# Attention recurrence in 64-token chunks, its matmuls as 64x64 tiles in one stretch, its outputs one head pair later

## The edit

- The chunk is 64 tokens, so each group of 128 holds two, with a state between them (`hmid`). The running sum of log decays restarts every 64 tokens and is centred on its 32nd.
- The scores are 64x64 blocks on the diagonal only; mask and masked scores are half as large.
- All matmuls of the recurrence use 64x64 tiles of the array, 4 groups of 16: outputs within the chunk of pair N-3, scores of N-1, products of N-2, outputs from the state of N-3.
- The state is f32; outputs are evacuated one pair later, q has four buffers, and y's normalisation is placed one pair later.

```diff
+            def intra(N):
+
+                if N == 0:
+                    e.wait_ge(evF[5], FU1 // 6)
+                else:
+                    e.wait_ge(a_y, N)
+                e.wait_ge(v_st, N + 1)
+                j = N % NJ
+                for b in range(4):
+                    for c in range(2):
+                        for hh in range(2):
+                            v0 = D * b + 128 * j + 64 * hh
+                            s0 = 256 * hh + 64 * b
+                            i = mm(PY[c][64 * hh:64 * hh + 64, 64 * b:64 * b + 64],
+                                   V[64 * c:64 * c + 64, v0:v0 + 64], st[N % 2][64 * c:64 * c + 64, s0:s0 + 64],
+                                   start=(b == 0), stop=False, tile_position=(64 * c, 64 * hh))
+                i.then_inc(t_yi, 1)
+
             def scores(N):
                 for kind in ("Q", "K"):
                     n = AU[kind, N]
                     e.wait_ge(evA[n % 3], n // 3 + 1)
                 if N == 0:
-                    e.wait_ge(v_zero, 3)
-                else:
-                    e.wait_ge(v_st, 2 * N)
-                qn, kn = q[N % 3], k_[N % 3]
+                    for b in (3, 4):
+                        e.wait_ge(evF[b], FU1 // 6)
+                qn, kn = q[N % 4], k_[N % 3]
                 for b in range(4):
                     for hh in range(2):
-                        r = slice(64 * hh, 64 * hh + 64)
-                        mm(PSS[hh][0:64, 128 * b:128 * b + 128], kn[r, 128 * b:128 * b + 64],
-                           qn[r, 128 * b:128 * b + 128], start=(b == 0), stop=(b == 3), tile_position=(64 * hh, 0))
-                        n = mm(PSS[hh][64:128, 128 * b + 64:128 * b + 128], kn[r, 128 * b + 64:128 * b + 128],
-                               qn[r, 128 * b + 64:128 * b + 128], start=(b == 0), stop=(b == 3),
-                               tile_position=(64 * hh, 64))
-                n.then_inc(t_s, 1)
-
-            def outputs(N):
+                        for c in range(2):
+                            t0 = 128 * b + 64 * c
+                            r = slice(64 * hh, 64 * hh + 64)
+                            i = mm(PX[hh][64 * c:64 * c + 64, 64 * b:64 * b + 64], kn[r, t0:t0 + 64],
+                                   qn[r, t0:t0 + 64], start=(b == 0), stop=(b == 3),
+                                   tile_position=(64 * hh, 64 * c))
+                i.then_inc(t_s, 1)
+
+            def products(N, first):
+
                 a, j = N // NJ, N % NJ
-                e.wait_ge(v_st, 2 * N + 2)
-                if N > 0:
-                    e.wait_ge(a_y, N)
-                else:
-                    e.wait_ge(evF[5], FU1 // 6)
                 if j % 4 == 0:
-
                     n = AU["V", NJ * a + j + 3]
                     e.wait_ge(evA[n % 3], n // 3 + 1)
+                e.wait_ge(s_kt[N % 3], 16 * (N // 3 + 1))
                 for b in range(4):
-                    for hh in range(2):
-                        v0 = D * b + 128 * j + 64 * hh
-                        i = mm(PY[64 * hh:64 * hh + 64, 128 * b:128 * b + 128], V[:, v0:v0 + 64],
-                               st[N % 2][hh][:, 128 * b:128 * b + 128], start=(b == 0), stop=False,
-                               tile_position=(0, 64 * hh))
-                i.then_inc(t_yi, 1)
-                e.wait_ge(s_kt[N % 3], 16 * (N // 3 + 1))
-                if a < NG - 1:
-                    if N > 0:
-                        e.wait_ge(v_h, N)
-                    for b in range(4):
-                        i = mm(PH[:, 128 * b:128 * b + 128], kT[N % 3][:, 128 * b:128 * b + 128],
-                               V[:, D * b + 128 * j:D * b + 128 * j + 128], start=(b == 0), stop=(b == 3))
-                    i.then_inc(t_h, 1)
-                e.wait_ge(v_hp, N + 1)
+                    for c in range(2 if a < NG - 1 else 1):
+                        for hh in range(2):
+                            v0 = D * b + 128 * j + 64 * hh
+                            k0 = 128 * b + 64 * hh
+                            i = mm(PX[c][64 * hh:64 * hh + 64, 256 + 64 * b:256 + 64 * b + 64],
+                                   kT[N % 3][64 * c:64 * c + 64, k0:k0 + 64], V[64 * c:64 * c + 64, v0:v0 + 64],
+                                   start=(first and b == 0), stop=(b == 3), tile_position=(64 * c, 64 * hh))
+                i.then_inc(t_h, 1)
+
+            def from_state(N):
+
                 e.wait_ge(t_yi, N + 1)
+                e.wait_ge(v_hp1, N + 1)
                 for b in range(4):
-                    i = mm(PY[:, 128 * b:128 * b + 128], hp[N % 3][:, 128 * b:128 * b + 128],
-                           q[N % 3][:, 128 * b:128 * b + 128], start=False, stop=(b == 3))
+                    for c in range(2):
+                        for hh in range(2):
+                            t0 = 128 * b + 64 * c
+                            s0 = 256 * c + 64 * b
+                            r = slice(64 * hh, 64 * hh + 64)
+                            i = mm(PY[c][r, 64 * b:64 * b + 64], hp[N % 4][r, s0:s0 + 64], q[N % 4][r, t0:t0 + 64],
+                                   start=False, stop=(b == 3), tile_position=(64 * hh, 64 * hh))
                 i.then_inc(t_y, 1)
 
-            e.wait_ge(s_memset, 13)
+            def block_of(N):
+
+                if N - 2 < NN:
+                    x_free(N)
+                if N >= 3:
+                    intra(N - 3)
+                if N - 1 < NN:
+                    scores(N - 1)
+                if N >= 2 and N - 2 < NN:
+                    products(N - 2, N - 1 >= NN)
+                if N >= 3:
+                    from_state(N - 3)
...
                 if N >= 1:
-                    scores(N - 1)
-                if N >= 2:
-                    outputs(N - 2)
+                    block_of(N)
...
+            def factor(N, c):
+                f = Fc[:, 8 * (N % 3):8 * (N % 3) + 8].rearrange("p (b c) -> p b c", c=2)
+                return f[:, :, c:c + 1].to_broadcast([128, 4, HC])
+
+            def chunk_factors(N):
+                e.wait_ge(a_A, N + 1)
+                now = 8 * (2 * (N % NJ) + (N // NJ) % 2)
+                e.tensor_tensor(Fc[:, 8 * (N % 3):8 * (N % 3) + 8], E1[:, 8 * (N % 2):8 * (N % 2) + 8],
+                                E2[:, now:now + 8], ALU.mult).then_inc(v_f, 1)
+
+            def state_first(N):
+
                 j = N % NJ
-                e.wait_ge(a_A, N + 1)
                 if N >= NJ:
                     e.wait_ge(v_h, N - NJ + 1)
                 else:
-                    e.wait_ge(v_zero, 3)
-                if N >= 3:
-                    e.wait_ge(t_y, N - 2)
-                s1_, s2_ = 8 * (N % 3), 4 * ((N + NJ) % (2 * NJ))
-                for b in range(4):
-                    i = e.scalar_tensor_tensor(
-                        hp[N % 3][:, 128 * b:128 * b + 128].rearrange("p (h c) -> p h c", h=2),
-                        hst[:, TW * j + 128 * b:TW * j + 128 * b + 128].rearrange("p (h c) -> p h c", h=2),
-                        A2[:, s2_ + b:s2_ + b + 1],
-                        A1[:, s1_ + 2 * b:s1_ + 2 * b + 2].unsqueeze(2).to_broadcast([128, 2, 64]),
-                        ALU.mult, ALU.mult)
-                i.then_inc(v_hp, 1)
+                    e.wait_ge(v_zero, 1)
+                if N >= 4:
+                    e.wait_ge(t_y, N - 3)
+                e.wait_ge(v_f, N + 1)
+                e.tensor_tensor(by_b(hp[N % 4][:, 0:256]), by_b(hst[:, 256 * j:256 * j + 256]), factor(N, 0),
+                                ALU.mult).then_inc(v_hp0, 1)
 
             def mask_s(N):
-                for hh in range(2):
-                    if hh == 0:
-                        e.wait_ge(t_s, N + 1)
-                        if N >= 2:
-                            e.wait_ge(t_y, N - 1)
-                    e.tensor_tensor(bt(st[N % 2][hh][:]), bt(PSS[hh][:, :]),
-                                    mask[:].unsqueeze(1).to_broadcast([128, 4, CT]), ALU.mult).then_inc(v_st, 1)
+                e.wait_ge(t_s, N + 1)
+                if N >= 1:
+                    e.wait_ge(t_h, N)
+                if N >= 2:
+                    e.wait_ge(t_y, N - 1)
+                out = st[N % 2][:].rearrange("p (h b t) -> p h b t", h=2, b=4)
+                e.tensor_tensor(out, PXv[:, :, 0:256].rearrange("p h (b t) -> p h b t", b=4),
+                                mask[:].unsqueeze(1).unsqueeze(1).to_broadcast([128, 2, 4, HC]),
+                                ALU.mult).then_inc(v_st, 1)
+
+            def state_between(N):
+                e.wait_ge(t_h, N + 1)
+                if N > 0:
+                    e.wait_ge(v_hp1, N)
+                e.wait_ge(v_hp0, N + 1)
+                e.tensor_tensor(hmid[:], PX[0][:, 256:512], hp[N % 4][:, 0:256], ALU.add).then_inc(v_hmid, 1)
+
+            def state_second(N):
+                e.wait_ge(v_hmid, N + 1)
+                e.tensor_tensor(by_b(hp[N % 4][:, 256:512]), by_b(hmid[:]), factor(N, 1), ALU.mult).then_inc(v_hp1, 1)
 
```

(168 more changed lines are left out.)

2 lines of the change are left out of this document (removed).

## The computation

```python
q, k, v = heads(x @ Wq.T), heads(x @ Wk.T), heads(x @ Wv.T)
a = jax.nn.sigmoid(heads(x @ Wg.T))
def step(h, inp):
    q_t, k_t, v_t, a_t = inp
    h = a_t[..., None] * h + k_t[..., None] * v_t[..., None, :]
    y_t = jnp.einsum('bhd,bhde->bhe', q_t, h)
    return (h, y_t)
_, y = jax.lax.scan(step, h0, (q, k, v, a))
return layernorm(y) @ Wo.T
```

## Baseline

| | before |
|---|---|
| time, median of 3 (range) | 2757.42 us (2757.12 to 2757.42) |
| span of the profiled execution, slowest core | 3286.4 us |
| TensorE busy (matmuls) | 3215.7 us, 98%, 17288 recorded |
| VectorE busy | 2112.3 us, 64% |
| ScalarE busy | 1391.2 us, 42% |
| granted TensorE clock, all cores | 0.813 to 0.817 |
| chain that ended last | PE 97%, issue 1%, DMA 1%, DVE 1% |

### Profiler output for the unedited kernel

One profiled execution on the slowest core, in us unless ns is written; L12 is line 12 of the kernel. 1 busy time (PEld: TensorE's weight loads), 2 busy tenths in 40 slices (PEclk: granted clock), 3 DMA queues, 4 the chain that ended last, 5 costly groups with the idle time before them and its releaser, 6 DMA issues.

```text
span 3286.4 us, 53859 instructions; the slowest of 8 cores (3274.2 to 3286.4 us)
## 1 busy us (share of the span) xinstructions
PE 3215.7 (98%) x17288; PEld 1415.5 (43%) x17580; DVE 2112.3 (64%) x3570; ACT 1391.2 (42%) x2846; POOL 218.4 (7%) x365
## 2 busy tenths in 40 slices
PE   7999999999999999999999999999999999999999
PEld 3444444444444444444444444444444444444443
DVE  5656666566576766676766676766675656556663
ACT  3544444344344344434344443344433444444441
POOL 1000000000001100111100111100110000000000
PEclk8888888888878888888888888888788888888887
DMA  9635774464313312233312233312264434334332
GB/s 149 146 96 148 167 139 111 119 133 116 84 26 76 76 42 54 67 75 76 75 39 59 66 75 76 70 43 60 65 186 103 116 90 115 97 96 116 86 107 77
DMA packets 218413, 305.56 MB, mean 93 GB/s; under 512 B 77856, under 2 KB 127008, under 8 KB 217120
## 3 DMA queue, kind: packets, MB, share of 16 engines
q0 software_dynamic: 79632, 134.27, 21.0%
q1 hardware_dynamic: 138512, 167.81, 17.6%
HBM read 243.35 MB, written 109.05 MB: 107 GB/s over the span
## 4 chain that ended last, share of the span: by engine, by line
PE 97%; issue 1%; DMA 1%; DVE 1%; ACT 0%; POOL 0%; DVEq 0%; ACTq 0%; POOLq 0%
PE P L434 97%; DMA s_W_wkf<-wkf 1%; DVE s_xb L991 0%; DVE s_lam L1157 0%; DVE s_la L1159 0%; DVE s_xk L1017 0%; ACT s_em L866 0%; POOL s_xb L369 0%; DVE s_xn L1055 0%; DVE s_k L1174 0%; DVE s_hp L1187 0%; DVE s_xres L1048 0%; DVE s_st L1201 0%; ACT s_la L882 0%; DVE s_tr L1037 0%
## 5 line engine op out<-in xcount | busy, mean ns | idle before, releaser
L434 PE MATMUL P<-s_xk,s_W_wkf 128*128 128x512 bf16 x1985 | 539.3, 437 | 15.6 <-DMA s_W_wkf<-wkf 6.9
L434 PE MATMUL P<-s_xr,s_W_wr 128*128 128x512 bf16 x2012 | 540.4, 436 | 3.6 <-issue 0.6
L434 PE MATMUL P<-s_kact,s_W_wvf 128*128 128x512 bf16 x2015 | 540.2, 436 | 2.9
L1037 DVE SCALAR_TENSOR_TENSOR s_tr<-P,s_s 128x512 bf16<-128x512 f32 x256 | 176.5, 692 | 414.1 <-PE P L434 399.3
L783 ACT ACTIVATE s_kr<-P 128x512 bf16<-128x512 f32 x256 | 149.5, 597 | 539.4 <-PE P L434 529.4
L434 PEld LDWEIGHTS P<-s_kact,s_W_wvf 128*128 128x128 bf16 x2048 | 222.7, 109 | 314.4 <-issue 314.3
L434 PEld LDWEIGHTS P<-s_xr,s_W_wr 128*128 128x128 bf16 x2048 | 222.4, 109 | 313.8 <-issue 313.4
L434 PEld LDWEIGHTS P<-s_xk,s_W_wkf 128*128 128x128 bf16 x2048 | 220.1, 109 | 317.7 <-issue 312.6
L434 PE MATMUL P<-s_xn,s_W_wk 128*128 128x512 bf16 x1024 | 291.5, 437 | 3.2 <-DVE s_k L1174 2.3
L434 PE MATMUL P<-s_xn,s_W_wq 128*128 128x512 bf16 x993 | 283.0, 436 | 6.0 <-issue 6.0
L434 PE MATMUL P<-s_W_wv,s_xn 128*128 128x512 bf16 x1023 | 280.0, 436 | 0.1
(11 more groups left out here) (101 smaller groups left out, 3587.1 us busy)
## 6 DMA issues: line engine op xcount, KB each, us to landing
s_xres<-x SPq DMA_DIRECT2D x64, 1024.0 KB, 8.4
s_xb<-x POOLq DMA_DIRECT2D x96, 512.0 KB, 8.3
x<-s_xres SPq DMA_DIRECT2D x32, 1024.0 KB, 6.9
s_xa<-x POOLq DMA_DIRECT2D x128, 256.0 KB, 3.8
x<-s_xa POOLq DMA_DIRECT2D x128, 256.0 KB, 3.8
o<-s_xres SPq DMA_DIRECT2D x32, 1024.0 KB, 4.8
s_W_wkf<-wkf POOLq DMA_DIRECT2D x1, 2048.0 KB, 23.1
s_W_wr<-wr POOLq DMA_DIRECT2D x1, 2048.0 KB, 34.9
```

Source lines behind the costliest of these rows:

```text
L434: return e.matmul(*args, skip_group_check=True, **kw)
L1037: e.scalar_tensor_tensor(tr[:, tile(m % 2)], P[n % 6][:, :], 0.5, sg[phase(i)][:, tile(m)], ALU.mult, ALU.mult).then_inc(evF[n % 6], 1)
```

## Expected

TensorE, busy for 98% of the span, was taken to set the end. A stretch of 1.12 us, 0.29 less than 1.41, saves 37 us over 128 stretches, times 0.84 is 31 us: 2727 us, range 2695 to 2768.

## On the chip

Change in run time: +0.35%.

The changed kernel took 2767.57 us (median of 6), the kernel before 2757.42. It is slower by 10 us. The ratio is 1.0035, 95% interval 1.0023 to 1.0048. The time is that of the slowest core; the median of the eight cores went from 2753 to 2761 us.

What follows compares the result with a forecast made beforehand.

Steps and rivals of the forecast that it cites:

- Four tiles run at once, at 8 to 17 ns a tile: Small matmuls of the attention stretch: 8 ns a tile at best, 17 ns as the scores before, put at about 14 ns.
- The strongest way to the other side: Each small matmul with its weight load costs 24 ns to issue: stretch 1.76 us, kernel 2795 us; slower had 18%.
- A change of tile shape costs 0.11 us, and two are left: TensorE's attention stretch: three changes of tile shape at 0.11 us each before; the change leaves two, 0.22 us.
- So the stretch is the tiles plus 0.22 us: TensorE's attention stretch after the change: 0.88 us at best, 1.30 at 17 ns a tile, forecast 1.12 against 1.41.
- The timed run is 0.84 of the profiled one: Whole kernel: times are 2757/3286 = 0.84 of the profiled span, so 37 us saved there become 31 us.
- Where the change acts TensorE is never starved: In the attention stretch TensorE doesn't stand waiting for work, so only the cost of its small matmuls counts.
- VectorE's work shrinks, and neither it nor the later outputs move the end: VectorE has less work and outputs one pair later loosen its waits; neither changes the kernel's end.

## Afterwards

### Why the prediction was wrong

The forecast was 31 us less (2727 us); the kernel came out 10 us slower, at 2767.57 against 2757.42.

**Main cause of the outcome.** The recurrence's small matmuls run in one stretch of each head-pair step, four groups of 16 tiles with semaphore waits between them. The new groups are so short, 0.126 us, that TensorE's queue can't hide those waits behind them, each of which takes it about 0.11 us even when long met. The pauses between the groups came to 0.113 + 0.054 + 0.167 = 0.33 us at best and 0.42 on average, in place of 0.36 before, nearly all of it at changes of tile shape, which the forecast struck out. They ate the whole gain: the stretch was 1.25 us on average before and 1.27 after. With the same waits moved ahead of the stretch the changed kernel took 2735.98 us, 31.6 us less; with two redundant waits added it took 2790.77, 23 us more; and the kernel before, its waits moved likewise, took 2760.71 and gained nothing. By the stretches alone the kernel would have ended about where it was (128 x 0.02 = 3 us slower). The rest comes mainly from VectorE, which made TensorE wait in one step of every eight (10.83 us in place of 10.03); with half of one piece of its work placed a step earlier the wait was gone.

**Step by step.**

- *Four tiles run at once, at 8 to 17 ns a tile.* Right, and better than assumed: 8 ns, where the forecast had 14 at the lower clock (about 11 at the full one). The outputs from the state, which use two of the four tiles, took 0.246 us; the forecast had 0.26 at the lower clock, 0.22 at the full one. The strongest way to the other side that was named, 24 ns to issue each tile, didn't happen.
- *A change of tile shape costs 0.11 us, and two are left.* It fits: 0.093 us into the tiles and 0.125 out of them. That the kernel before didn't owe its pauses to waits was shown by moving its waits: they stayed at 0.146 and 0.152 us. And where the shape stays and only banks and operands change, the pause was 0.022 us.
- *So the stretch is the tiles plus 0.22 us.* This step failed. It took "no change of shape" for "no pause". The sum had no term for the waits between the groups, whose pauses came to 0.33 to 0.42 us, because in the kernel before they cost nothing: longer groups covered them. A cost that is hidden in a profile was taken for one that isn't there. By the other terms the stretch would have been 0.624 + 0.218 = 0.84 us at this clock; with nearly all waits moved it measured 0.95.
- *The timed run is 0.84 of the profiled one.* A smaller slip: the kernel before's stretch is 1.24 us at the full clock, 0.88 of the 1.41 read at 0.813, so part of it doesn't go with the clock.
- *Where the change acts TensorE is never starved.* True of the trace it was read from, at a granted clock of 0.813, and not at the full one: there TensorE already waited 0.16 us for VectorE in step 6 of each group of 8 head-pair steps. VectorE's operations take as long at either clock (0.69 us for the scaling of `q`), so the slower TensorE had hidden them.
- *VectorE's work shrinks, and neither it nor the later outputs move the end.* Its busy time did shrink, from 1044 to 988 us between the first and the last Q projection. The conclusion failed. What counted was one chain, in step 5 of each group of 8 steps. Timeline of VectorE in the kernel before:

```profile
1263.55 0.69 DVE L1168 TENSOR_TENSOR s_q<-P,s_ep 128x512 bf16<-128x512 f32 x1 [0.56 <-PE P L434]
...
1267.94 2.49 DVE L991 TENSOR_TENSOR s_xb<-s_xb,s_nm 128x1024 bf16<-128x1024 bf16 x4
...
1272.28 1.40 DVE L1236 SCALAR_TENSOR_TENSOR s_xa<-P,s_wob,s_xa 128x512 f32<-128x512 f32 x2
```

and in the changed one:

```profile
1351.63 0.69 DVE L1225 TENSOR_TENSOR s_q<-P,s_ep 128x512 bf16<-128x512 f32 x1 [0.57 <-PE P L448]
...
1353.42 0.69 DVE L1234 TENSOR_TENSOR s_k<-P,s_em 128x512 bf16<-128x512 f32 x1 [0.50 <-PE P L448]
1354.30 0.69 DVE L1269 TENSOR_TENSOR s_st<-P,s_mask 128x512 bf16<-128x512 f32 x1 [0.19 <-PE P L448]
1354.91 0.41 DVE L1278 TENSOR_TENSOR s_hmid<-P,s_hp 128x256 f32<-128x256 f32 x1
1355.43 0.43 DVE L1282 TENSOR_TENSOR s_hp<-s_hmid,s_Fc 128x256 bf16<-128x256 f32 x1
...
1356.63 2.49 DVE L1047 TENSOR_TENSOR s_xb<-s_xb,s_nm 128x1024 bf16<-128x1024 bf16 x4
...
1360.97 1.40 DVE L1322 SCALAR_TENSOR_TENSOR s_xa<-P,s_wob,s_xa 128x512 f32<-128x512 f32 x2
```

From `s_q` to the centring of `xb` it is 4.39 us before and 5.00 after, though the operations between are 0.56 us shorter in sum. VectorE now stands idle for 1.0 us in between: 0.50 until the K projection is through (before, scaling the state took 1.13 us and filled this time), 0.19 ahead of masking, and three times 0.10 where one of its operations needs the result of the last. The other groups are alike (masking waits 0.17 to 0.35 us), but for one of 14 in which `s_q` itself came 0.35 us late and the end did not.

What masking waits for are the outputs from the state. They were put one pair later, into the same stretch as the scores, and masking waits for their semaphore (`t_y`); on core 6 it was the last to come ahead of every pause of masking above 0.05 us. Before the change the same wait asked for outputs of the step before. So the later outputs did not loosen VectorE's waits, they added one. Over the whole run, after the change:

```profile
DVE s_k L1234 <- PE P L448: 37.7, 73, 2.1
DVE s_st L1269 <- PE P L448: 29.1, 93, 2.5
```

Before, the scaling of `k` waited 1.6 us for TensorE and masking none. The masked scores are read only by the outputs within the chunk, so waiting for those might do; no run tried it.

The additions to `xa` start 11.48 us after the Q projection of step 5 (1349.49), 10.86 before the change (1261.42), and TensorE, which needs the bank that the first of them frees, waits 0.66 us in place of 0.16: the chain had no room left. With half of the centring moved a step earlier, step 6 fell from 10.83 to 10.01 us and the attention part by 12 us.

- Not in the prediction at all: five waits stand ahead of the first tile where there were three, and in step 4 they are worked off in the open, behind matmuls that wait for a mean. Moved ahead of those, step 4 fell from 10.65 to 10.3 us.

In all core 0 took 7.6 us more: 12.1 more in the 14 groups, 2.2 and 6.3 less in the first and the last, and 4 more behind the last Q projection (715.5 us to the last matmul, 711.7 before), a part that holds three blocks of the recurrence, with a third turn for the last outputs. On core 6, the slowest in the trace, TensorE stood still twice more, for 2.1 and 2.3 us, in the midst of the tiles of the outputs from the state, with no wait there. What held it is open.

### What to carry to other kernels

Before cutting matmuls smaller, count the semaphore waits between them and hold 0.11 us for each against the length of the group that has to hide it; where the groups get shorter than that, put the waits ahead of the stretch, behind a long group of matmuls. A cost that a profile doesn't show may be hidden behind the very time that a change removes, or behind a clock lower than that of the timed runs. And an engine with less work can still come later: follow the chain to the buffer that the bound engine needs next, and look how much room it has. When work is moved a step later, look which waits now fall into the same step.

### What the runs showed of the hardware

- Sixteen 64x64 tiles with 64 columns each, spread over the four quarters of the array, start within 0.126 us, 8 ns apart on average, each with its own weight load; on two quarters (the diagonal) the 16 take 0.246 us. The Trainium skill, page "TensorE: Matmul & The Clock Gate", section "Back-to-back issue gap", gives an issue floor of about 25 ns for 1 to 64 columns. Within one quarter the trace agrees, with a tile every 31 to 32 ns in the median; across quarters it doesn't hold, as three of four tiles start about 3 ns after the one before, and there the measurement decides.
- A wait on TensorE's queue whose semaphore has its value lasts 51 ns in the record, yet the next wait comes 105 ns later at the earliest (four exceptions among some 4,670). The Trainium skill, page "Perfetto Trace Analysis", section "Sequencer-only Instruction (DRAIN, etc)", says that only the execution of such an instruction is in the profile, the rest being a hidden tail. The trace agrees: 51 ns are shown, and 105 to 126 are taken.
- Where the tile shape changes there are 0.09 to 0.1 us beyond the streaming of the last tile, at either end of a stretch of tiles. A change of PSUM bank and operands alone doesn't cost that: with the waits away two groups of the same shape followed each other with 22 ns from the last tile to the first.
